# Cross-attention with keys and queries stacked by element through DRAM, queries a batch ahead, and all batches unrolled

**Profile.** The page is one execution under the profiler, slowest core; times in us unless marked ns, Lnnn a source line. Parts: engine busy times, 40 slices in busy tenths (PEclk is TensorE's granted clock), DMA queues, the critical chain, the costliest instruction groups (busy, mean ns, idle before and its releaser), DMA issues. The chain is left out here.

```text
span 1528.5 us, 33838 instructions
## 1 busy us (share of the span) xinstructions
PE 1405.4 (92%) x10594; PEld 1198.0 (78%) x10595; DVE 1047.0 (68%) x2485; ACT 710.9 (47%) x2193; POOL 543.2 (36%) x483
## 2 busy tenths in 40 slices
PE   6999999999947999999999999999999629999997
PEld 5899989999846888888888888888888417777775
DVE  6888988899845777777777777777777313434433
ACT  7888778878713344344344344344444202222221
POOL 2454454545536234334334334324324121212122
PEclk9999999999987999999999999999999759999999
DMA  3212221222123121101111101111110061001000
GB/s 145 50 43 58 66 60 37 64 62 65 33 65 97 52 66 56 52 21 55 53 40 55 53 21 55 53 42 53 53 30 17 9 214 42 30 28 31 31 28 13
DMA packets 74859, 80.13 MB, mean 52 GB/s; under 512 B 43625, under 2 KB 64585, under 8 KB 74282
## 3 DMA queue, kind: packets, MB, share of 16 engines
q1 hardware_dynamic: 69530, 64.71, 15.3%
q0 software_dynamic: 3968, 7.63, 1.7%
q10 hardware_dynamic: 1296, 7.01, 1.3%
HBM read 66.84 MB, written 12.99 MB: 52 GB/s over the span
## 5 line engine op out<-in xcount | busy, mean ns | idle before, releaser
L829 ACT ACTIVATE down<-b_bank 120x300 f32<-120x300 f32 (+3 forms) x384 | 193.7, 504 | 274.2 <-PE b_bank L726 269.9
L970 DVE TENSOR_REDUCE b_neg_max<-b_bank 125x1 f32<-125x361 f32 (+1 forms) x416 | 212.9, 530 | 103.3 <-PE b_bank L708 103.0
L644 POOL TENSOR_TENSOR b_q_hi<-b_qT_hi,b_block_of 96x500 fp32r<-96x500 f32 (+1 forms) x96 | 109.2, 1161 | 443.9 <-DVE b_qT_hi L912 443.9
L331 POOL TENSOR_TENSOR a_diag<-a_probs,a_ident 100x800 f32<-100x800 f32 x64 | 124.9, 1951 | 219.6 <-ACT a_probs L286 215.4
L286 ACT ACTIVATE a_probs<-a_scores,a_neg_max 100x100 f32<-100x100 f32 x512 | 185.6, 366 | 3.9 <-DVE a_share L378 2.1
L1186 PE MATMUL c_bank<-gate_up,c_x_T 128*128 x512 | 158.5, 463 | 0.6 <-ACT c_x_T L1236 0.6
L708 PE MATMUL b_bank<-b_k_hi,b_q_hi 97*125 97x362 f32 (+1 forms) x416 | 142.7, 346 | 2.9 <-DVE b_neg_max L970 1.9
L726 PE MATMUL b_bank<-b_q_hi,b_k_hi 98*120 98x300 f32 (+3 forms) x384 | 142.7, 372 | 0.3
L1186 PEld LDWEIGHTS c_bank<-gate_up,c_x_T 128*128 128x128 f32 x512 | 95.7, 192 | 49.2 <-issue 2.5
L726 PE MATMUL b_bank<-b_q_hi,b_k_lo 98*120 98x300 f32 (+3 forms) x384 | 132.8, 346 | 0.0
L726 PE MATMUL b_bank<-b_q_lo,b_k_hi 98*120 98x300 f32 (+3 forms) x384 | 132.4, 345 | 0.0
(11 more groups left out here) (185 smaller groups left out, 3397.7 us busy)
## 6 DMA issues: line engine op xcount, KB each, us to landing
a_shareT<-shares SPq DMA_DIRECT2D x128, 100.0 KB, 2.9
down<-in_ctxT SPq DMA_DIRECT2D x32, 362.0 KB, 3.0
gate_up<-in_gate_up SPq DMA_DIRECT2D x15, 704.0 KB, 5.5
gate_up<-x SPq DMA_DIRECT2D x64, 100.0 KB
down<-in_down ACTq DMA_DIRECT2D x8, 768.0 KB, 9.2
c_x_tile<-sorted SPq DMA_DIRECT2D x32, 128.5 KB, 2.1
a_x_raw<-in_xT SPq DMA_DIRECT2D x9, 400.0 KB, 4.1
a_x_nat<-in_x SPq DMA_DIRECT2D x8, 400.0 KB
```

What stands on the lines that cost most here:

```text
L331: pool.tensor_tensor(diag[:, c % 2].rearrange("s i b t -> s (i b) t"), probs[:, c % 2].rearrange("s i b t -> s (i b) t"), eye, ALU.mult).t ...
L644: pool.tensor_tensor(cols, raw(q[:, part, :]).unsqueeze(1).to_broadcast([PR, n, S]), block_of[:, h0:h0 + n].unsqueeze(2).to_broadcast([PR, ...
L829: act.activation(probs[0:n, j, col:col + w], exp_ps[e % 2][0:n, 0:w], ACT.Exp).then_inc(exp_done, 1)
L970: dve.tensor_reduce(neg_max[0:w, t:t + 1], stream_ps[t % 3][0:w, 0:S2], AX_X, ALU.max, negate=True).then_inc(max_done, 1)
```

**Old kernel.**

| | before |
|---|---|
| median of 3 runs | 1529.6 us (1529.48 to 1533.84) |
| profiled execution: its own time, span | 1530.35 us, 1528.5 us |
| TensorE matmul busy | 1405.4 us, 92% |
| VectorE busy | 1047.0 us, 68% |
| ScalarE busy | 710.9 us, 47% |
| GpSimd busy | 543.2 us, 36% |
| moved by DMA | 80.13 MB, mean 52 GB/s |

**Reference program.**

```python
# B=32, n=100, s=361, 16 heads of 16; x is the normalized result of self-attention
q = (x @ q_w + q_b).reshape(b, n, h, d)
kv = (context @ kv_w + kv_b).reshape(b, s, 2, h, d)
k = kv[:, :, 0]
v = kv[:, :, 1]
attn = jnp.einsum('bnhd,bshd->bhns', q, k) * d ** (-0.5)
attn = jnp.where(context_mask[:, None, None, :], -jnp.inf, attn)
attn = jax.nn.softmax(attn, axis=-1)
out = jnp.einsum('bhns,bshd->bnhd', attn, v).reshape(b, n, c)
x = _layernorm(x + out @ proj_w + proj_b)
```

**Change tried.**

- The three products of a score become one: per pair of heads, 96 contraction rows hold 2 heads x 16 elements x 3 parts (keys high, low, high against queries high, high, low), element by element. Row 96 is the mask, rows 97 and 98 the maximum's high and low part. There are 16 score-row matmuls a batch instead of 13, and 24 shifted matmuls of 200 columns instead of 36 of 300 or 500.
- Keys and queries reach that order by way of DRAM: ScalarE and VectorE write the parts for all 128 rows (8 heads), a transfer writes them out, another reads them back into the stacks. The mask rows are laid into the keys' DRAM tensor once, at the start. Stacks have three buffers.
- Keys are made a batch ahead of their score rows, queries nearly two. GpSimd's spreading of queries goes; GpSimd now makes the context's low part and multiplies by the inverses.
- The sums of the softmax are moved by DMA to 64 partitions, inverted there and brought back through DRAM, instead of a matmul and a reciprocal of 128 x 400. The values' bias is folded into the projection's bias, and values leave PSUM by ScalarE.
- All positions of cross-attention are unrolled, for b from -2 to 34.
- The experts' `down` weights no longer lend their memory to cross-attention.

```diff
-PARTS = [(0, 5), (5, 5), (10, 6)]
-PR = 96
-MASK_ROW, MAX_ROW = 96, 97
+PARTS = [(0, 8), (8, 8)]
+PR = 128
+PAIRS = N2 // 2
+STACK = 6 * D2
+MASK_ROW, MAX_ROW, ROWS = STACK, STACK + 1, STACK + 3
 CTX = [(0, 121), (121, 120), (241, 120)]
-TILES = [(p, S * h0 + w * i, w) for p, (h0, n) in enumerate(PARTS)
-         for w in [S * n // (4 if n == 5 else 5)] for i in range(S * n // w)]
-RUNS = [(0, 0, 500), (1, 500, 500), (2, 1000, 300), (2, 1300, 300)]
...
+        sums, inv_sums = sb("b_sums", [64, 4 * 4 * S // 64]), sb("b_inv_sums", [64, 4 * 4 * S // 64])
-        qT_hi, qT_lo = (sb(f"b_qT_{n}", [PR, 3, S], F32R) for n in ("hi", "lo"))
-        q_hi, q_lo = (sb(f"b_q_{n}", [PR + 2, 2, N2 * S], F32R) for n in ("hi", "lo"))
-        k_hi, k_lo = (sb(f"b_k_{n}", [PR + 2, 2, 3, SC], F32R) for n in ("hi", "lo"))
+        k_parts, q_parts = sb("b_k_parts", [PR, 2, 3, SC], F32R), sb("b_q_parts", [PR, 2, 3, S], F32R)
+        k_stack, q_stack = sb("b_k_stack", [ROWS, 3, PAIRS, SC], F32R), sb("b_q_stack", [ROWS, 3, PAIRS, 2, S], F32R)
...
+        def run(position):
+            for b in range(-2, B + 3):
+                position(b)
...
+            def queries_out(n):
+                if live(n):
+                    sp.wait_ge(q_evac, n + 1)
+                    sp.dma_start(io["queries"][n % 2].rearrange("t r a s -> r t (a s)"),
+                                 raw(q_parts[:, :, :, :]).rearrange("r t a s -> r t (a s)")).then_inc(q_out, 16)
+            def stack_queries(n):
+                if live(n):
+                    sp.wait_ge(q_out, 16 * n + 16)
+                    wait(sp, shifted_ready, 12 * (n - 2))
+                    for h in range(2):
+                        sp.dma_start(raw(q_stack[48 * h:48 * h + 48, n % 3, :, h, :]),
+                                     io["queries"][n % 2].rearrange("t (j h d) a s -> h (d a) (t j) s", j=J, h=2)[h]).then_inc(q_in[n % 3], 16)
+            def keys_out(n, t):
+                if live(n):
+                    sp.wait_ge(k_evac, 2 * n + t + 1)
+                    sp.dma_start(io["keys"][n, t, :, 0:2 * D2].rearrange("j r a s -> j r (a s)"),
+                                 raw(k_parts[:, t]).rearrange("r a s -> r (a s)")).then_inc(k_out[t], 16)
+            def stack_keys(n, t):
+                if live(n):
+                    sp.wait_ge(k_out[t], 16 * n + 16)
+                    wait(sp, shifted_ready, 12 * (n - 2))
+                    sp.dma_start(raw(k_stack[0:MASK_ROW + 1, n % 3, J * t:J * t + J, :]),
+                                 io["keys"][n, t].rearrange("j r a s -> (r a) j s")[0:MASK_ROW + 1]).then_inc(k_in[t][n % 3], 16)
+            def sums_over(n):
+                if live(n):
+                    sp.wait_ge(o_evac, n + 1)
+                    wait(sp, inv_ready, n)
+                    sp.dma_start(sums[:, :], o_raw[D2:128:32, :].rearrange("q (r c) -> q r c", r=16)).then_inc(sums_in, 16)
...
+            def inverses_away(n):
+                if live(n):
+                    sp.wait_ge(inv_ready, n + 1)
+                    sp.dma_start(io["inverses"][n % 2].rearrange("q (r c) -> (q r) c", r=16), inv_sums[:, :]).then_inc(inv_out, 16)
+            def inverses_back(n):
+                if live(n):
+                    sp.wait_ge(inv_out, 16 * n + 16)
+                    wait(sp, o_normed, n)
+                    sp.dma_start(inv, io["inverses"][n % 2].unsqueeze(1).to_broadcast([4, 32, 4 * S])).then_inc(inv_in, 16)
...
+                inverses_away(b - 2)
+                keys_out(b + 1, 0)
+                stack_queries(b + 1)
+                inverses_back(b - 2)
+                keys_out(b + 1, 1)
+                stack_keys(b + 1, 0)
+                stack_keys(b + 1, 1)
+                sums_over(b - 1)
+                if b == 0:
...
-                for i, (blk, q) in enumerate(((q_hi, qT_hi), (q_lo, qT_lo))):
-                    if i == 1 and live(b - 3):
-                        pool.wait_ge(slot_steps, 4 * (b - 3) + 3)
-                    if live(b):
-                        pool.wait_ge(q_split, 2 * b + i + 1)
-                        for part, (h0, n) in enumerate(PARTS):
-                            cols = blk[0:PR, p, S * h0:S * (h0 + n)].rearrange("r (h s) -> r h s", h=n)
-                            pool.tensor_tensor(cols, raw(q[:, part, :]).unsqueeze(1).to_broadcast([PR, n, S]),
...
+            def context_lo(n):
+                if live(n):
+                    pool.wait_ge(c_hi_made, n + 1)
+                    wait(pool, v_ready, 3 * (n - 1))
+                    pool.tensor_tensor(c_lo[:, n % 2], c_T[:, :, :], raw(c_hi[:, n % 2]), ALU.subtract).then_inc(c_split, 1)
+            def scale(n):
+                if live(n):
+                    pool.wait_ge(inv_in, 16 * n + 16)
+                    wait(pool, y_ready, n)
+                    pool.tensor_tensor(o_T, o_raw[:, :], inv, ALU.mult).then_inc(o_normed, 1)
...
+            def keys(n, t):
+                if live(n):
+                    if n == t == 0:
+                        pe.wait_ge(w_split, 1)
+                    if t == 0:
+                        pe.wait_ge(c_split, n + 1)
+                        pe.wait_ge(q_evac, n + 1)
+                    else:
+                        pe.wait_ge(k_evac, 2 * n + 1)
                     for i, (w, c) in enumerate(passes(wk_hi, wk_lo, c_hi, c_lo)):
                         for k in range(KE):
+                            last = pe.matmul(front_ps[:, 0:SC], w[:, k, PR * t:PR * t + PR], c[:, n % 2, k, :],
                                              start=(i == k == 0), stop=(i == 2 and k == KE - 1))
                     last.then_inc(k_ready, 1)
+            def values(n, turn):
+                if live(n):
+                    i = VALUES[turn]
...
+            def rows(n, t):
+                if live(n):
+                    if t == 0:
+                        pe.wait_ge(q_in[n % 3], 32 * (n // 3) + 32)
+                    if t % 8 == 0:
+                        pe.wait_ge(k_in[t // 8][n % 3], 16 * (n // 3) + 16)
+                    if t < 3:
+                        pe.wait_ge(v_evac, 3 * n + VALUES.index(t) + 1)
+                    else:
+                        pe.wait_ge(max_done, 16 * n + t - 2)
+                    pe.matmul(stream_ps[t % 3][0:S, 0:SC], q_stack[0:MASK_ROW + 1, n % 3, t // 2, t % 2, :],
+                              k_stack[0:MASK_ROW + 1, n % 3, t // 2, :], start=True, stop=True).then_inc(score_ready, 1)
+            def shifted(n, e):
+                if live(n):
+                    r, j = e // 3, e % 3
+                    c0, w = CTX[j]
+                    if e == 0:
+                        pe.wait_ge(max_in[n % 3], 32 * (n // 3) + 32)
+                    wait(pe, exp_done, 12 * n + e - 1)
+                    for i in range(2):
+                        last = pe.matmul(exp_ps[e % 2][0:w, 2 * S * i:2 * S * i + 2 * S], k_stack[:, n % 3, 2 * r + i, c0:c0 + w],
+                                         q_stack[:, n % 3, 2 * r + i, :, :].rearrange("r h s -> r (h s)"), start=True, stop=True)
+                    last.then_inc(shifted_ready, 1)
...
+            def position(b):
+                keys(b + 1, 0)
+                for t in range(3):
+                    rows(b, t)
+                for e in range(12):
+                    shifted(b - 1, e)
+                    rows(b, 3 + e)
+                    if e == 1:
+                        turn(b - 3)
+                    if e == 3:
+                        keys(b + 1, 1)
+                    if e == 4:
+                        route(b - 3)
+                    if e in (4, 7, 10):
+                        attend(b - 1, (e - 4) // 3)
+                    if e == 8:
+                        turn_x1(b + 2)
+                        slots(b - 3)
+                rows(b, 15)
+                project(b - 2)
+                maxima(b)
+                attend(b - 1, 3)
+                values(b + 1, 0)
+                queries(b + 2)
+                values(b + 1, 1)
+                values(b + 1, 2)
...
+            def queries_hi(n):
+                if live(n):
+                    act.wait_ge(q_ready, n + 1)
+                    wait(act, q_out, 16 * n)
+                    for t in range(2):
+                        last = act.activation(q_parts[:, t, 0:2, :], front_ps[:, S * t:S * t + S].unsqueeze(1).to_broadcast([PR, 2, S]),
+                                              ACT.Identity, bias=q_bias[:, t:t + 1])
+                    last.then_inc(q_hi_made, 1)
+            def keys_hi(n, t):
+                if live(n):
+                    act.wait_ge(k_ready, 2 * n + t + 1)
+                    wait(act, k_out[t], 16 * n)
+                    act.activation(k_parts[:, t, 0:3:2, :], front_ps[:, 0:SC].unsqueeze(1).to_broadcast([PR, 2, SC]),
+                                   ACT.Identity, bias=k_bias[:, t:t + 1]).then_inc(k_hi_made, 1)
...
+            def maxima_over(n):
+                if live(n):
```

(181 more changed lines are left out.)

568 lines of the change are left out of this document (199 added, 369 removed).

**Effect.** The edit cost 94.4% of the run time.

The changed kernel takes 2978.06 us (median of 4 runs, 2973.03 to 2980.73) against 1531.21 us before: 1.944 times as long, 95% interval 1.940 to 1.949.

The account below looks back on a forecast made before the run. The prediction took TensorE to bound cross-attention, with VectorE ending waits after the change. 32 batches times 4.7 us saved 150 us: 1530 - 150 + 25 = 1405, with late transfers 1410 us, range 1355 to 1490.

Parts of the forecast that it names:

- the price of the transfers: Cross-attention: about 3.5 MB added a batch, 29 us one after another at the context's pace, issued ahead and mostly hidden.
- The rival it named: Round trips through memory do not overlap, SyncE's queue holds inverses and keys back: 25 us a batch, 1620 us; slower 0.09.
- What TensorE saves: Cross-attention, per batch: shifted scores 4.2 us less, keys, queries and sums 1.9 less, score rows 0.5 more; about 17.4 needed.
- VectorE's 16 maxima with the small steps amid them: Cross-attention, per batch: 16 maxima of 0.53 us, 8.5 us, and about 4 us of small steps; VectorE ends waits.
- the stretch in which no score row is ready: Cross-attention, per batch: values, queries and the projection, about 6 us on TensorE, add to VectorE's part for about 18.3 us.
- The once-paid cost of a longer pipe and larger tiles to clear: Setup and pipe fill: one stage longer and larger tiles to clear, 25 us more, once.
- GpSimd's masked copies: Cross-attention in the kernel before: masked copies of 1.16 us were off the path.

**Why the prediction was wrong.**

**The main cause of the outcome, missing from the forecast.** The kernel takes 2978 us because each of the two reads of a batch's key stacks has 97 rows, and all of its 549 KB go through one of the 16 DMA engines at 24 GB/s. With rows 0 to 95 read in one transfer and the mask's row in another, and nothing else changed, the kernel took 1708.9 us: 1269 us of the 1447 us of loss (2978.1 against 1531.2), from one row. The pieces of 1,448 bytes and their order stayed the same, so the gathering by element is not the cause. With the cut between row 7 and row 8 instead, which leaves 89 rows, it took 2869.0 us in its one run. This agrees with the Trainium skill, "DMA: Bandwidth & Descriptors", section "Why a DMA increments its semaphore by 16 and not by 1": a transfer uses the largest number of engines up to 16 that divides the sizes of the slowest dimension of both its sides, and 97 leaves one.

**The step that failed: the price of the transfers.** The prediction took the pace of the context's load, 362 KB landed in 3.0 us, for all of the 3.5 MB a batch that it counted (the profiles show 95.6 MB more over 32 batches, 3.0 MB each), and called the transfers mostly hidden. The context's load has 128 rows, and the rate belongs to that shape: the read of 97 rows ran on one engine, which the two reads of a batch keep busy for some 46.6 us (2 x 388 pieces of 60 ns) where a batch of 18.3 us was forecast; the write of the key parts, with 4 groups of 32 rows on its DRAM side, at about 100 GB/s, the rate of four engines. With the key parts written by 128 rows on both sides as well, the kernel took 1516.0 us, 193 us less again. That is below the 1528.1 us of the kernel before in the same runs, so these two shapes are all of the loss.

**The rival it named.** The prediction gave slower a chance of 0.09; its way there was round trips through memory that do not overlap and an ordered queue of SyncE that holds things back, at 1620 us. The direction was that of the result and the mechanism was not. SyncE was indeed held, up to 23 us at a time. But with the softmax sums moved to ScalarE's queue alone the kernel still took 2926.8 us (one run), and the hold went over to the next transfer in SyncE's queue. The cause was the load of one engine; the queue chose who waited for it.

**What TensorE saves.** The prediction counted 5.6 us a batch less on TensorE. It made a batch of 18.3 us, against 23, out of two stretches: VectorE's 16 maxima with the small steps amid them, 8.5 and 4 us, and about 6 us of TensorE's work in which no score row is ready (as written, the three add to 18.5). Before, a batch takes 22.7 us. With both transfers mended it takes 21.4, so this term, which was to bring 150 us over 32 batches, brings 42 over the 31 that can be measured. TensorE's own part came close: its busy time, 22.3 us a batch before, is 19.0 with both transfers mended and 17.9 in the fastest kernel of the next paragraph, where about 17.4 was forecast. Volume is not the reason: with about half of the moved bytes left out (91 GB/s instead of 187) the kernel took 1505.4 us, 10.5 less.

**A step that changed engines.** The diff moved the context's low part from VectorE to GpSimd, and the prediction passed it over. GpSimd takes 1.73 us for it, and when the two coincide, as in 18 of 32 batches, a step of VectorE that takes 0.23 us otherwise lasts 1.76 us. TensorE then stands idle for 1.3 us, and in one such batch its granted clock over the next 6 us was 0.53, nearly all at the lower of its two levels. Put back on VectorE, with both transfers mended, the kernel took 1486.1 us, 30 less and 20.5 us a batch, and the granted clock rose from 0.91 to 0.99. By the start times of the maxima, the time from a batch's first to its last fell from 13.4 to 12.5 us on average, and the time from there to the next batch's first stayed at about 8.0. At full clock this stretch is 13.1 us with the hold and 12.35 without it, VectorE's 0.9 us for the subtraction included; in the nine batches of the kernel with GpSimd's subtraction that had no hold it is 13.0, at a granted clock of 0.87. So the hold and the lower clock both have a part in the 30 us, and how large each is was not separated. The hold fits the Trainium skill, "SBUF — State Buffer", section "Who interferes with whom": VectorE and GpSimd share a pair of ports to SBUF, which the first to ask gets for its whole instruction, and VectorE's `tensor_scalar`, which this step is, is among the operations that can ask for it. Which of the two asked first cannot be read here, since their records start within 0.03 us of each other.

**The stretch that was sized too short.** In this fastest kernel the stretch of maxima, 12.5 us, is as long as forecast, but the stretch in which no score row is ready is 8.0 us where the prediction had 6. That is the 2 us between its 20.5 us a batch and the forecast. No run tried it. Its trace shows a part: TensorE's projection waits 21.7 of 500 us, 0.9 us a batch, for GpSimd's multiplication by the inverses, which the change sends through DRAM.

**The clock.** In the changed kernel TensorE is at half clock for much of each batch: the granted clock is 0.60 over the batches, with idle stretches of TensorE of about 18 and 22 us in a batch, where it was 0.99 before the change. That is a consequence of the wait; with these waits gone it was 0.91, and 0.99 with the subtraction back on VectorE.

**What was right.** The once-paid cost of a longer pipe and larger tiles to clear was put at 25 us. With both transfers mended the low part of the first batch's maxima is made at 506.1 us, before it was at 482.5: 23.6 us. How much of it is the pipe and how much the clearing was not tried. And GpSimd's masked copies lay off the path, as said: in the kernel before no wait of TensorE between 560 and 1200 us is put down to GpSimd.

**What to carry to other kernels.**

Price a transfer by its shape and not by its bytes: look at the outermost size on both sides. Here 96 and 128 rows were fast and 97, 89 and 4 x 32 slow, and by the rule above a multiple of 16 is the size to aim at; one row added for convenience (96 to 97) put the whole transfer on one engine of 16. When DMA looks idle on average and SyncE's issues take 20 us, look for a stretch in which the share stands at one sixteenth. And a subtraction handed to GpSimd is not free for VectorE: look for small VectorE instructions that start and end with it.

**What the runs showed of the hardware.**

- One DMA engine carries 24 GB/s in pieces of 1,448 bytes, one in 60 ns. With 97 and with 89 rows a read ran at that rate and a share of 6.6% of the 16 engines; a write with 4 x 32 rows on one side and 128 on the other ran at 93 to 104 GB/s, about four engines' rate.
- SyncE's issue of a transfer is itself held while one engine works off a read of 388 pieces: the next such read took 14 to 17 us to issue, and the transfer behind that 23 us, whether it was one of 6.2 KB or the context's 362 KB. With 96 rows a stack and keys written by 128 rows the issues of one batch took 0.3 to 1.3 us.
- A VectorE step on 100 x 8 elements lasted 1.76 us when GpSimd's subtraction of 128 x 724 started within 0.03 us of it, and 0.23 us when it started 0.47 us later or more.
- In one batch a granted clock of 0.53, nearly all at the lower level, stood for 6 us behind an idle of TensorE of only 1.3 us. In that kernel not every batch had such a stretch; with the subtraction on VectorE they became rare and the granted clock was 0.99 over 600 to 1100 us.
